# Two-layer expert stages: second product in plain fp32 from raw weights, without second-layer splits

**Trace summary.** One profiled execution on the slowest core, in us unless ns is written; L12 is line 12 of the kernel. 1 busy time (PEld: TensorE's weight loads), 2 busy tenths in 40 slices (PEclk: granted clock), 3 DMA queues, 4 the chain that ended last, 5 costly groups with the idle time before them and its releaser, 6 DMA issues. The chain is left out here.

```text
span 2803.3 us, 39085 instructions
## 1 busy us (share of the span) xinstructions
PE 1698.1 (61%) x9748; PEld 1423.5 (51%) x9748; DVE 1776.0 (63%) x4363; ACT 1211.0 (43%) x2415; POOL 960.1 (34%) x1126
## 2 busy tenths in 40 slices
PE   2068725988328886038359983799940314777770
PEld 2046624766217676036249972688840213666660
DVE  6047665577578886227578878688868103677775
ACT  0057614666226674027247763466620102455440
POOL 1746625667420000546310000000000772255551
PEclk9999957999759997569669995799955657877775
DMA  7234322144222230123233310222200210244444
GB/s 311 76 96 135 103 67 68 62 122 137 89 58 83 88 90 4 60 61 106 81 90 104 100 43 4 83 76 84 60 1 1 82 54 27 76 133 138 134 124 159
DMA packets 187714, 243.13 MB, mean 87 GB/s; under 512 B 35504, under 2 KB 144560, under 8 KB 186384
## 3 DMA queue, kind: packets, MB, share of 16 engines
q1 hardware_dynamic: 163280, 190.06, 23.6%
q0 software_dynamic: 24256, 51.04, 5.3%
HBM read 145.19 MB, written 95.80 MB: 86 GB/s over the span
## 5 line engine op out<-in xcount | busy, mean ns | idle before, releaser
L1875 PE MATMUL a_pso<-Y,select 128*128 128x128 f32 x3072 | 413.8, 279 | 4.0 <-ACT Y L1969 2.9
L1875 PEld LDWEIGHTS a_pso<-Y,select 128*128 128x128 f32 x3072 | 381.2, 193 | 22.3 <-ACT Y L1969 10.1
L552 POOL DMA_INDIRECT in_rows<-Y,sent_to x320 | 324.2, 1013 | 181.4 <-issue 99.8
L945 POOL DMA_INDIRECT out_rows<-m_yr,m_ids x248 | 266.8, 1076 | 174.9 <-ACT m_yr L1068 110.0
L1810 POOL COPY select<-a_vx 128x64 f32<-128x64 f32 x192 | 45.6, 238 | 727.7 <-PE a_pso L1875 705.6
L1098 DVE TENSOR_TENSOR m_wl<-m_raw,m_wh 128x512 fp32r<-128x512 f32 x112 | 93.3, 836 | 272.8 <-POOL m_wh L929 237.0
L1327 POOL DMA_INDIRECT out_rows<-m_yr,m_ids x190 | 191.0, 1005 | 218.4 <-ACT m_yr L1433 161.1
L1140 DVE TENSOR_TENSOR m_hl<-m_hf,m_hh 128x1024 fp32r<-128x1024 f32 x156 | 195.1, 1251 | 81.7 <-ACT m_hh L1058 61.0
L1854 PE MATMUL a_pss<-a_ring,a_stat 128*128 128x512 f32 x384 | 178.1, 479 | 57.9 <-DMA a_stat<-stat_rows 37.7
L1950 ACT ACTIVATE scratch<-a_rot 128x512 f32<-128x512 f32 x256 | 161.3, 630 | 117.5 <-DVE a_rot L2050 111.5
L115 PE MATMUL m_psy<-m_hh,m_wh 128*128 128x512 f32 x344 | 145.7, 424 | 83.3 <-DVE m_hl L1522 45.8
(11 more groups left out here) (248 smaller groups left out, 4669.7 us busy)
## 6 DMA issues: line engine op xcount, KB each, us to landing
m_raw<-in_L3f_w SPq DMA_DIRECT2D x99, 192.0 KB
a_ring<-mov_rows SPq DMA_DIRECT2D x576, 32.0 KB
a_stat<-stat_rows SPq DMA_DIRECT2D x72, 256.0 KB, 4.3
in_rows<-xn SPq DMA_DIRECT2D x7, 2448.0 KB, 30.4
select<-in_rows SPq DMA_DIRECT2D x62, 272.0 KB
select<-in_rows SPq DMA_DIRECT2D x95, 136.0 KB
m_raw<-in_L0f_w SPq DMA_DIRECT2D x25, 512.0 KB
n_got<-out_rows SPq DMA_DIRECT2D x24, 512.0 KB, 4.1
```

What stands on the lines that cost most here:

```text
L552: pool.indirect_dma_start(k.in_rows[:], bass.IndirectOffsetOnAxis(ap=k.sent_to[:, j, i:i + 1], axis=0), rows[:, i], None).then_inc(sem, 16)
L945: pool.indirect_dma_start(k.out_rows[:], bass.IndirectOffsetOnAxis(ap=ids[:, b % IDX, i:i + 1], axis=0), yr[:, b % 2, i], None).then_inc(y ...
L1875: last = pe.matmul(pso[j % 2][:, D * o:D * o + D], window, prob[:, j % 2, g, D * (h % 4):D * (h % 4) + D], start=r == 0, stop=r == OCT - 1)
```

**Starting point.**

| what | value |
|---|---|
| median time | 2800.79 us |
| profiled execution: its own time, its span | 2805.03 us, 2803.3 us |
| busy: PE, DVE, ACT, POOL | 61%, 63%, 43%, 34% |
| blocks of m0 (window 168 to 352 us) | 23 blocks |
| shared steps of m1 (window 460 to 555 us) | 16 steps in 95.00 us, PE busy 90.68 us, PEclk 1.00 |
| blocks of m3 (window 1230 to 1365 us) | 16 blocks in 135.00 us, PE busy 112.03 us |
| DVE low part of 512 weight columns (`m_wl`) | mean 836 ns, x112 |
| PE four transposes of one output (`m_psz`) | 0.66 us together |
| three matmuls of one split product, 128x512 | starts at 204.81, 205.12, 205.36, then 205.59: 0.78 us for the first three, 0.69 or 0.70 us for the next |

**Reference program.**

```
h = relu(einsum('bsd,edf->bsef', x, W1) + b1)            # first product
y = einsum('bsef,efd->bsed', h, W2) + b2                 # second product
out = einsum('bsed,bse->bsd', y, combine)
...
h_sh = gelu(einsum('bsd,nfd->bsnf', x, Wfc_sh))          # stage m1: 2 shared experts too
shared_out = einsum('bsnf,ndf->bsd', h_sh, Wproj_sh)
```

**Patch.** The second product uses the raw fp32 weights and one fp32 inner layer: one fp32 matmul in the place of three fp32r ones. The copies and subtractions for the second layer's weights and for the inner layer are gone. The raw weights have four slots in place of three, are freed by the second product, and the first fetch is of two blocks in place of three. VectorE's list is in another order.

```diff
-    RAW = 3
+    RAW = 4
+    FIRST = 2
...
-                    sp.wait_ge(down_low.sem, down_low.done(n - RAW))
+                    sp.wait_ge(second.sem, second.done(last_use(n - RAW)))
...
 # GpSimd
-            up_for(0)
-            down_for(0)
-            up_for(1)
-            down_for(1)
-            up_for(2)
+            for b in range(3):
+                up_for(b)
             for b in range(blocks):
                 if b + 3 < blocks:
                     up_for(b + 3)
-                if b + 2 < blocks:
-                    down_for(b + 2)
                 return_rows(b)
...
 # TensorE, second product
-                    pe.wait_ge(hsplit.sem, hsplit.done(2 * t + p))
+                    pe.wait_ge(acted.sem, acted.done(2 * t + p))
...
-                        last = mm3(pe, psy[o % 2][:], wh[:, v, w], wl[:, v, w], hh[:, t % 2, h], hl[:, t % 2, h],
-                                   start=opens and n == 0, stop=closes(t) and n == FT - 1)
+                        last = pe.matmul(psy[o % 2][:], raw[:, v, w], hf[:, t % 2, h],
+                                         start=opens and n == 0, stop=closes(t) and n == FT - 1)
...
 # ScalarE: two activations for each half of the inner layer in place of four
-                    for dst in (hf[:, p], hh[:, t % 2, p * HB:p * HB + HB]):
-                        for f in range(2):
...
+                    for f in range(2):
...
+                        last = act.activation(hf[:, t % 2, mine], psu[p][:, half], func, bias=by)
...
 # VectorE
                 for t in range(lo, hi):
+                    if blocks_too and t + 2 < hi:
+                        low_up(t + 2)
+                        place(t + 2 - pre, 0)
+                        split_x(t + 2 - pre)
                     if t > lo and closes(t - 1):
                         evacuate(out_of(t - 1))
                     if blocks_too and t + 2 < hi:
-                        low_up(t + 2)
-                        split_x(t + 2 - pre)
-                        place(t + 2 - pre, 0)
-                    if t + 1 < hi:
-                        split_h(t + 1, t + 2 - pre if blocks_too and t + 2 < hi else None)
-                        if blocks_too:
-                            low_down(t + 1)
-                        if blocks_too and t + 2 < hi:
-                            place(t + 2 - pre, 3)
+                        for step in range(1, 4):
+                            place(t + 2 - pre, step)
```

More of the change, by code:

```diff
@@ L808, in moe_phase @@
         raw = k.sb(f"{name}_raw", [128, RAW, WC], F32, here)
-        wh = k.sb(f"{name}_wh", [128, 2, WC], F32R, here)
-        wl = k.sb(f"{name}_wl", [128, 2, WC], F32R, here)
+        wh = k.sb(f"{name}_wh", [128, 2, UP], F32R, here)
+        wl = k.sb(f"{name}_wl", [128, 2, UP], F32R, here)
         xr = k.select[:, :2 * ROWS_IN * TPC * DW].bitcast(F32).rearrange("p (s t d) -> p s t d", s=ROWS_IN, d=DW)
@@ L813, in moe_phase @@
         xl = k.sb(f"{name}_xl", [128, 2, CH], F32R, here)
-        hf = k.sb(f"{name}_hf", [128, 2, HB], F32, here)
-        hh = k.sb(f"{name}_hh", [128, 2, 2 * HB], F32R, here)
-        hl = k.sb(f"{name}_hl", [128, 2, 2 * HB], F32R, here)
+        hf = k.sb(f"{name}_hf", [128, 2, 2 * HB], F32, here)
         ys = k.sb(f"{name}_ys", [128, 2, CH], F32, here)
@@ L834, in moe_phase @@
         up_high = k.counter("up_high", loads - shared, slots=0)
-        shared_high = k.counter("shared_high", 2 * shared, slots=0)
+        shared_high = k.counter("shared_high", shared, slots=0)
         up_low = k.counter("up_low", loads)
-        down_high = k.counter("down_high", loads - shared, slots=0)
-        down_low = k.counter("down_low", loads)
         turned = k.counter("x_turned", blocks)
@@ L843, in moe_phase @@
         acted = k.counter("acted", 2 * steps)
-        hsplit = k.counter("h_split", 2 * steps)
         second = k.counter("second_product", steps)
@@ L905, in fetch_rows @@
                     .then_inc(there.sem, 16)
-            for n in range(min(loads, shared + RAW)):
+            for n in range(min(loads, shared + FIRST)):
                 fetch_weights(n)
@@ L912, in _ @@
             for b in range(blocks):
-                n = shared + RAW + b // max(fixed, 1)
+                n = shared + FIRST + b // max(fixed, 1)
                 if n < loads and b % max(fixed, 1) == 0:
@@ L922, in _ @@
             send_rows(k, pool, k.rows, top, sent.sem)
[L924 to L929, removed]
             def up_for(b):
                 n = load_of(pre + b)
[L933 to L939, removed]
+                if b > 0 and n == load_of(pre + b - 1):
+                    return
+                pool.wait_ge(w_in[n % RAW].sem, w_in[n % RAW].done(n // RAW))
+                if n >= 2:
+                    pool.wait_ge(first.sem, first.done(2 * last_use(n - 2) + 1))
+                pool.tensor_copy(wh[:, n % 2], raw[:, n % RAW, :UP]).then_inc(up_high.sem, 1)
             def return_rows(b):
@@ L991, in down @@
             def down(t):
-                v, o = load_of(t) % 2, out_of(t)
+                v, o = load_of(t) % RAW, out_of(t)
                 opens = t >= pre or t % shared == 0
-                pe.wait_ge(down_low.sem, down_low.done(load_of(t)))
                 if opens:
@@ L1035, in _, with high @@
                 act.nop().then_inc(s.sem, s.credit)
-            def high(n, part):
+            def high(n):
                 there = w_in[n % RAW]
                 act.wait_ge(there.sem, there.done(n // RAW))
-                act.activation(wh[:, n % 2, part], raw[:, n % RAW, part], ACT.Copy).then_inc(shared_high.sem, 1)
+                act.activation(wh[:, n % 2], raw[:, n % RAW, :UP], ACT.Copy).then_inc(shared_high.sem, 1)
             def keep_x(b):
@@ L1051, in curve @@
                     act.wait_ge(first.sem, first.done(2 * t + p))
-                    act.wait_ge(hsplit.sem, hsplit.free(2 * t + p))
                     act.wait_ge(second.sem, second.free(t))
-                    for dst in (hf[:, p], hh[:, t % 2, p * HB:p * HB + HB]):
-                        for f in range(2):
-                            half = slice(f * CH, f * CH + CH)
-                            by = b1[:, n % 4, 2 * p + f:2 * p + f + 1] if bias else 0.0
-                            last = act.activation(dst[:, half], psu[p][:, half], func, bias=by)
+                    for f in range(2):
+                        half = slice(f * CH, f * CH + CH)
+                        mine = slice((2 * p + f) * CH, (2 * p + f) * CH + CH)
+                        by = b1[:, n % 4, 2 * p + f:2 * p + f + 1] if bias else 0.0
+                        last = act.activation(hf[:, t % 2, mine], psu[p][:, half], func, bias=by)
                     last.then_inc(acted.sem, 1)
@@ L1070, in _ @@
             for n in range(shared):
-                high(n, slice(0, UP))
-                high(n, slice(UP, WC))
+                high(n)
             def one(lo, hi):
@@ L1092, in _, with low @@
         def _(dve):
-            for s in (up_low, down_low, xsplit, hsplit, evac, zout):
+            for s in (up_low, xsplit, evac, zout):
                 dve.nop().then_inc(s.sem, s.credit)
-            def low(n, part, there, i, kept):
+            def low(n, there, i):
                 dve.wait_ge(there.sem, there.done(i))
-                dve.tensor_tensor(wl[:, n % 2, part], raw[:, n % RAW, part], wh[:, n % 2, part].bitcast(F32),
-                                  ALU.subtract).then_inc(kept.sem, 1)
+                dve.tensor_tensor(wl[:, n % 2], raw[:, n % RAW, :UP], wh[:, n % 2].bitcast(F32),
+                                  ALU.subtract).then_inc(up_low.sem, 1)
             def low_up(t):
@@ L1103, in low_up @@
                 if t == pre or n != load_of(t - 1):
[L1104 to L1109, removed]
+                    low(n, up_high, n - shared)
             def split_x(b):
@@ L1134, in place @@
                                              ALU.add, ALU.subtract).then_inc(placed.sem, 1)
[L1136 to L1143, removed]
             def evacuate(o):
@@ L1160, in _ @@
             for n in range(shared):
-                low(n, slice(0, UP), shared_high, 2 * n, up_low)
-                low(n, slice(UP, WC), shared_high, 2 * n + 1, down_low)
+                low(n, shared_high, n)
             def one(lo, hi):
@@ L1166, in one @@
                 if blocks_too:
[L1167 to L1178, removed]
+                    for b in range(min(2, blocks)):
+                        low_up(pre + b)
+                        split_x(b)
+                        for step in range(4):
+                            place(b, step)
                 for t in range(lo, hi):
+                    if blocks_too and t + 2 < hi:
+                        low_up(t + 2)
+                        place(t + 2 - pre, 0)
+                        split_x(t + 2 - pre)
                     if t > lo and closes(t - 1):
```

**Forecast.** It took a loop through GpSimd's stores and copy and VectorE's new order, 10.3 us a block, to bound the blocks, and TensorE the shared steps. 97 + 10 + 10 - 12 = 105 us more gave 2906 us, between 2845 and 2945.

**After the run.** New time over old: 1.0607, so slower.

The changed kernel takes 2973.33 us (median of 8 runs, 2966.45 to 2975.62) beside 2802.33 us before (8 runs, 2797.57 to 2806.25): ratio 1.0607, 95% interval 1.0594 to 1.0619, so 171 us more. The forecast was 2906 us, between 2845 and 2945.

A forecast was written before the change was run, and what follows sets the result against it.

The forecast's parts named there:

- Step 1: Blocks of m0 and m1: VectorE's new order closes the loop over one step, 10.3 us a block, 97 us more.
- Step 2: Third stage of blocks (m3): only every second block loads weights, so about 10 us more.
- Step 3: The 16 shared steps of m1: full on TensorE, 0.65 us more for each step, 10 us in all.
- Step 4: Starts of three stages: each about 4 us sooner, as the inner layer goes through fewer passes, 12 us back.
- The way to the other side: All 62 blocks: GpSimd's copies run ahead, no loop closes, TensorE's 7.3 us sets the block: 2755 us; chance of faster 0.10.

**Why the prediction was wrong in size, and right in direction.**

The change made the kernel slower, 171 us against the 105 forecast, and two causes make up the loss. The main one is VectorE's new order: with it alone undone the changed kernel took 2822.94 us in place of 2973.33, 150 us less. The second is a stall of the 16 shared steps: with GpSimd's row stores spread over these steps alone, it took 2917.98 us, 55 less. With both it took 2767.75 us, 206 less, and 1.1% under the kernel before (interval 0.9 to 1.3%). So what the change takes out is worth some 35 us, and its two side effects cost 206. By stages, the two with 23 blocks lost 73 us (forecast with their sooner starts: 89), the 16 shared steps between them 71 (forecast: 10), and the third stage of blocks 27.5 (forecast: 6).

**Step 1, VectorE's order closes the loop over one block: right in mechanism, somewhat too large.** The forecast was that the low part of the next weights, put ahead of the evacuation (the step in which VectorE takes an output out of PSUM), ties turning back, row copy, four indirect stores, high copy, low part, split and evacuation in one lap. The trace after shows that lap link by link; TensorE waited 2.47 us in it for an output that was long ready. Its length was forecast as 10.3 us and measured as 9.77 in m0. Four stores took 4.81 us and not 5.1, and the pieces overlap a little at their ends (VectorE's next operation starts 0.08 us before the last one's end), which a sum of durations counts twice. The lap of before was taken as 8.0 us, the stage divided by its 23 blocks; between evacuations it was 7.17 and 8.48 us in turn, 7.83 on average (196.42 to 203.59 to 212.07 us). So a lap grew by 1.94 us and not 2.3. The two stages lost 35.4 and 37.7 us, 73 together; the forecast was 97, less 8 for their starts.

**Step 2, the third stage of blocks loses 10 us, as only every second block loads weights there: too small, it lost 27.5.** In the middle of the stage a pair of laps took 20.6 us, where it was 15.0 before. The lap with the wait took 10.9 us, more than the 9.77 of the first stage. The lap without it took 8.2 to 9.6 us, though TensorE's own work was put at 7.3 us: after 3.22 us of waiting, the eight records of a second product took 6.01 us in place of 3.60, with a granted clock of 0.67 over that stretch (the two levels are 1.2 and 2.4 GHz). A wait that returns in every second block costs its own length and then the slower matmuls behind it. With the order undone this stage took 123.2 us, under the 131.8 of before, with laps of about 7.06 us.

**Step 3, the 16 steps of the shared experts are full on TensorE and pay 10 us for the longer product: this is the step that failed.** The price of the product was right. The attention row that it was read from has four products in 1.13 us, which is 0.28 us each; the forecast's 0.21 to 0.24 fits the starts of its records, 0.11 us apart with two for each product. With the stall taken away, the steps took 97.4 and 98.0 us, against 89.4 before, 8 to 9 us more. By a page of the Trainium skill, FP8 and Floating Point Precision, section TensorE Precision Notes, true fp32 takes "4 passes through PE array". The trace agrees: a plain product is two records, eight records took 3.60 us at full clock, about 0.86 us for a product of 512 columns at its pitch, beside 0.23 us from one fp32r matmul of 512 columns to the next, 3.7 times as much.

But the steps took 160.4 us, 71 more than before. What failed is the assumption that a stage full on TensorE stays so, whatever else its engines stop doing. While GpSimd issued 64 indirect stores 1.27 us apart without a gap, ScalarE saw TensorE's results late, by 7.8 us, then 18, then up to 48, though both engines were idle, and VectorE saw one 37 us late. Both started 0.02 us after the recorded update of TensorE's semaphore, so the update came late and not their answer. The lag was gone within 10 us of the end of the last store. A copy of 1 us on GpSimd after each fourth store, waiting for nothing, brought the steps to 98.0 us and the lag to 0.04 us. So the density of the stores is the cause. That the plain fp32 product brings the stall was tested and fell: with three fp32r matmuls of the same shape in its place the steps still took 148.3 us.

What the change has to do with it is partly settled. The kernel before had 24 of its 64 stores in this stage stretched from 0.97 us to as much as 1.66, each started while a 1.23 us subtraction ran on VectorE that the change removed; its stores took 91.9 us in all and no lag went over 0.6 us. With such subtractions put back on unused tiles, in all steps but the first, five stores were stretched too (1.39 to 2.01 us), but the lag had already reached 2.3 us when the second of them came, few subtractions were let through, and the steps took 153.4 us. With subtractions that read one source from PSUM no store was stretched, also not the four that started while one ran. By the Trainium skill's page SBUF — State Buffer, section Who interferes with whom, a VectorE instruction with two SBUF inputs contends with a GpSimd instruction that reads SBUF, and one with at most one SBUF input, outside the 2-port modes, does not. The traces agree in both cases, by the numbers just given. The section infers that such a subtraction leaves the generation of DMA descriptors alone; here the issue of an indirect store did wait for it. That those gaps are what kept the kernel before clear of the stall fits all nine kernels (no stall at 91.9 us or more from first to last store, a stall at 84.2 or less), but no run put all of them back and nothing else, so this part stays open. By what path the stores hold TensorE's updates back, no row shows.

The profile of before had a warning that was passed over. From its page:

```profile
L1421 ACT ACTIVATE m_gate<-m_psu 128x256 f32<-128x256 f32 (+1 forms) x127 | 55.7, 438 | 276.2 <-remote 164.1
```

This is ScalarE in the last expert stage, where other shared steps run beside 128 such stores, 166.0 us from first to last. The shared steps there took 227 us, and ScalarE's lag behind TensorE grew to 30 us. The same stall was in the old kernel already, in a place that the change does not touch.

**Step 4, each of three starts comes about 4 us sooner, 12 in all: right for two of them.** From the first turning of rows to the first evacuation the first stage took 23.5 us before and 19.3 after (156.6 to 180.1, 157.1 to 176.4), the second 20.0 and 16.2, the third only 22.2 and 20.9: 4.2, 3.7 and 1.4 us, 9 in all.

**The way to the other side** (the loop doesn't close, TensorE's 7.3 us set the block, 2755 us) didn't come about, but it describes the repaired kernel: with the order undone and the stores spread, a lap took 7.05 us and the whole 2767.75 us.

**What to carry to other kernels.**

When work is taken off engines that are not full, read what is left of their lists in order: the time is decided by which wait now stands ahead of the operation that another engine needs, and a loop that closed over two steps may close over one. Put what frees the bottleneck's buffer ahead of anything that waits for a slow neighbour. And ask of the removed work whether it slowed something that does harm at full rate; a long row of indirect stores from GpSimd beside a stage that passes results from TensorE to ScalarE in small steps wants gaps.

**What the runs showed of the hardware.**

- Beside a row of indirect stores issued by GpSimd 1.27 us apart, ScalarE saw TensorE's results up to 48 us late (55 us in one kernel) and VectorE up to 37 us late (55 in one), while results from ScalarE reached TensorE in about 0.1 us. The late piece was the recorded update of the semaphore; the engines started 0.02 us after it. The lag built up from half to half and was gone within 10 us of the last store. About 1 us without a store after each fourth one kept it at 0.04 us.
- An indirect store that GpSimd started 0.06 to 0.9 us into a 1.23 us subtraction on VectorE with both sources in SBUF ended 0.84 or 0.85 us after that subtraction's end (29 stores in two kernels), and so took 1.18 to 2.01 us in place of 0.97. A store already under way when the subtraction came took 0.97 us. So did seven that started within 0.04 us of the subtraction's own start, and there the subtraction took 1.28 to 1.30 us. Four that started inside a subtraction of 0.7 us with a source in PSUM took 0.97 us too.
- After an idle stretch of 3.22 us the same eight matmul records took 6.01 us in place of 3.60, at a granted clock of 0.67 over that stretch, so partly at the lower of the two levels (1.2 and 2.4 GHz).
